# Tree attention as one pipeline over all items, with the causal mask as a GpSimd product

### Which function is being tuned?

```python
paths = sigmoid(x @ Wp + bp)            # 16 heads x depth 5
pq, pk = paths[..., :, None, :], paths[..., None, :, :]
agree = pq * pk + (1 - pq) * (1 - pk)
sim = cumprod(agree, axis=-1).sum(axis=-1) / 5
attn = softmax(where(causal_mask, -inf, sim), axis=-1)   # 2048 x 2048, causal
ctx = einsum('bhqk,bhkd->bhqd', attn, V)                 # then ctx @ Wo
x = layernorm(x + ctx @ Wo)
```

### What does the change do?

The causal matmul is gone; GpSimd multiplies the 128x128 diagonal block of the exponentials of four heads by a 0/1 triangle, and value products and adds of those tiles wait for it. Scores have three half-step buffers in PSUM in place of two, paid for by one bank each (not two) for numerators and denominators. ScalarE copies the numerators out of PSUM, VectorE takes the reciprocal, and GpSimd normalises in SBUF. Value products follow two steps after the scores. A group's denominators come after the value products of the third step after it, where they came in the middle of the fourth step after it. All engines run one sequence over all items: the loop body begins four steps into an item and ends four steps into the next.

```diff
-            pool.memset(core.causal[:], 0.0).then_inc(made, 1)
+            pool.memset(core.causal[:], 1.0).then_inc(made, 1)
...
-            pool.affine_select(out=core.causal[:], in_=core.causal[:], compare_op=ALU.is_ge, fill=CAUSAL,
-                               base=0, pattern=[[-1, P]], channel_multiplier=1).then_inc(made, 1)
+            pool.affine_select(out=core.causal[:], in_=core.causal[:], compare_op=ALU.is_ge, fill=0.0,
+                               base=0, pattern=[[1, P]], channel_multiplier=-1).then_inc(made, 1)
...
         stored = Steps(sem("ctxT_stored"), QC)
         scored = Steps(sem("scored"), 2 * len(STEPS))
         exped = Steps(sem("exped"), 2 * len(STEPS))
+        masked = Steps(sem("diagonal_masked"), NT * QC)
         pv_done = Steps(sem("pv_done"), len(STEPS))
+        num_kept = Steps(sem("numerators_kept"), QC)
         summed = Steps(sem("probs_summed"), len(GROUPS))
         den_done = Steps(sem("den_done"), len(GROUPS))
+        inverted = Steps(sem("den_inverted"), QC)
         normed = Steps(sem("ctx_normed"), QC)
         chain = sem("attention_chain")
-        NUM, DEN = (4, 5), (6, 7)
-        LAG, DEN_LAG = 1, 3
+        HALVES, NUM, DEN = 3, 6, 7
+        LAG, DEN_LAG, AHEAD = 2, 3, 4
         psum = core.psum
         block = stack.enter_context(nc.Block())
...
         def group_of(n):
             qc, kt = STEPS[n]
             return GROUPS.index((qc, kt // NT))
+        def last_of(qc):
+            return STEPS.index((qc, NT * (qc + 1) - 1))
+        def places(n, u):
+            first_bank = 2 * ((2 * n + u) % HALVES)
+            return psum[:, first_bank:first_bank + 2, :]
+        def run(eng, at):
+            for n in range(AHEAD):
+                at(0, n, False)
+            with eng.Fori(0, ITEMS - 1) as j:
+                for n in range(AHEAD, len(STEPS) + AHEAD):
+                    at(j, n, True)
+            for n in range(AHEAD, len(STEPS) + AHEAD):
+                at(ITEMS - 1, n, False)
         @block.sync
         def _(sp):
...
                 qc, kt = STEPS[n]
                 q0 = first(qc, kt)
+                half = 2 * n + u
                 if kt == 0 and u == 0:
                     pe.wait_ge(loaded[qc], (j + 1) * (16 * LOADS))
-                pe.wait_ge(exped.sem, exped.part(j, 2 * n + u - 1))
-                for h in (2 * u, 2 * u + 1):
-                    diagonal = kt >= NT * qc
-                    last = nc.tensor.matmul(psum[:, h, q0:CH], keyT[:, kt // NT, h, (kt % NT) * P:(kt % NT + 1) * P],
-                                            queryT[:, qc, h, q0:CH], start=True, stop=not diagonal)
-                    if diagonal:
-                        last = nc.tensor.matmul(psum[:, h, q0:q0 + P], core.causal[:], core.identity16[:],
-                                                start=False, stop=True)
+                pe.wait_ge(exped.sem, exped.part(j, half - 1 if half < 2 else half - 2))
+                to = places(n, u)
+                for e in range(2):
+                    h = 2 * u + e
+                    last = nc.tensor.matmul(to[:, e, q0:CH], keyT[:, kt // NT, h, (kt % NT) * P:(kt % NT + 1) * P],
+                                            queryT[:, qc, h, q0:CH], start=True, stop=True)
                 last.then_inc(scored.sem, 1)
             def weigh(j, n):
                 qc, kt = STEPS[n]
                 q0 = first(qc, kt)
                 p = probs[group_of(n) % 2][kt % NT]
-                pe.wait_ge(exped.sem, exped.part(j, 2 * n + 2))
+                if q0 or kt == NT * qc:
+                    pe.wait_ge(masked.sem, masked.part(j, kt + 1))
+                else:
+                    pe.wait_ge(exped.sem, exped.part(j, 2 * n + 2))
                 if kt == 0:
-                    pe.wait_ge(normed.sem, normed.part(j, qc - 1))
+                    pe.wait_ge(num_kept.sem, num_kept.part(j, qc))
                 for h in range(4):
-                    last = nc.tensor.matmul(psum[32 * h:32 * h + 32, NUM[qc % 2], q0:CH],
+                    last = nc.tensor.matmul(psum[32 * h:32 * h + 32, NUM, q0:CH],
                                             value[:, kt // NT, kt % NT, 32 * h:32 * h + 32],
                                             p[:, h, q0:CH], start=(kt == 0), stop=(kt == NT * (qc + 1) - 1))
                 last.then_inc(pv_done.sem, 1)
             def denominators(j, g):
                 qc, k = GROUPS[g]
+                if k == 0:
+                    pe.wait_ge(inverted.sem, inverted.part(j, qc))
                 pe.wait_ge(summed.sem, summed.part(j, g + 1))
                 for h in range(4):
-                    last = nc.tensor.matmul(psum[32 * h:32 * h + 32, DEN[qc % 2], :], core.ones[:, 0:32],
+                    last = nc.tensor.matmul(psum[32 * h:32 * h + 32, DEN, :], core.ones[:, 0:32],
                                             probs[g % 2][0][:, h, :], start=(k == 0), stop=(k == qc))
                 last.then_inc(den_done.sem, 1)
-            with pe.Fori(0, ITEMS) as j:
-                for n in range(len(STEPS) + LAG):
-                    if n < len(STEPS):
-                        scores(j, n, 0)
-                    g, late = divmod(n - DEN_LAG, NT)
-                    if late == 0 and 1 <= g < len(GROUPS):
-                        denominators(j, g - 1)
-                    if n < len(STEPS):
-                        scores(j, n, 1)
-                    if n >= LAG:
-                        weigh(j, n - LAG)
-                denominators(j, len(GROUPS) - 1)
+            def at(j, n, more):
+                if n < len(STEPS):
+                    scores(j, n, 0)
+                    scores(j, n, 1)
+                elif more:
+                    scores(j + 1, n - len(STEPS), 0)
+                    scores(j + 1, n - len(STEPS), 1)
+                w = n - LAG
+                if 0 <= w < len(STEPS):
+                    weigh(j, w)
+                elif w >= len(STEPS) and more:
+                    weigh(j + 1, w - len(STEPS))
+                g, late = divmod(n - DEN_LAG - (NT - 1), NT)
+                if late == 0 and 0 <= g < len(GROUPS):
+                    denominators(j, g)
+            run(pe, at)
         @block.scalar
         def _(act):
             exped.start(act)
-            with act.Fori(0, ITEMS) as j:
-                for n, (qc, kt) in enumerate(STEPS):
-                    q0, g = first(qc, kt), group_of(n)
-                    if kt % NT == 0:
-                        act.wait_ge(den_done.sem, den_done.part(j, g - 1))
-                    for u in range(2):
-                        act.wait_ge(scored.sem, scored.part(j, 2 * n + u + 1))
-                        nc.scalar.activation(probs[g % 2][kt % NT][:, 2 * u:2 * u + 2, q0:CH],
-                                             psum[:, 2 * u:2 * u + 2, q0:CH], ACT.Exp,
-                                             scale=1.0 / DEPTH).then_inc(exped.sem, 1)
+            num_kept.start(act)
+            def exps(j, n, u):
+                qc, kt = STEPS[n]
+                q0, g = first(qc, kt), group_of(n)
+                if kt % NT == 0 and u == 0:
+                    act.wait_ge(den_done.sem, den_done.part(j, g - 1))
+                act.wait_ge(scored.sem, scored.part(j, 2 * n + u + 1))
+                nc.scalar.activation(probs[g % 2][kt % NT][:, 2 * u:2 * u + 2, q0:CH], places(n, u)[:, :, q0:CH],
+                                     ACT.Exp, scale=1.0 / DEPTH).then_inc(exped.sem, 1)
+            def keep_numerators(j, qc):
+                act.wait_ge(stored.sem, stored.part(j, qc - 1))
+                act.wait_ge(pv_done.sem, pv_done.part(j, last_of(qc) + 1))
+                nc.scalar.activation(ctxT[qc % 2][:], psum[:, NUM, :], ACT.Copy).then_inc(num_kept.sem, 1)
+            def at(j, n, more):
+                for u in range(2):
+                    if n < len(STEPS):
+                        exps(j, n, u)
+                    elif more:
+                        exps(j + 1, n - len(STEPS), u)
+                    if u == 0:
+                        for qc in range(QC):
+                            if n == last_of(qc) + LAG:
+                                keep_numerators(j, qc)
+            run(act, at)
+        @block.gpsimd
+        def _(pool):
+            normed.start(pool)
+            masked.start(pool)
+            def mask(j, n):
+                qc, kt = STEPS[n]
+                q0 = first(qc, kt)
+                pool.wait_ge(exped.sem, exped.part(j, 2 * n + 2))
+                block = probs[group_of(n) % 2][kt % NT][:, :, q0:q0 + P]
+                nc.gpsimd.tensor_tensor(block, block, bc(core.causal[:].rearrange("p (a q) -> p a q", a=1), [P, 4, P]),
+                                        ALU.mult).then_inc(masked.sem, 1)
+            def normalise(j, qc):
+                pool.wait_ge(num_kept.sem, num_kept.part(j, qc + 1))
+                pool.wait_ge(inverted.sem, inverted.part(j, qc + 1))
```

(72 more changed lines are left out.)

### What does the profiler show before the change?

The page is one execution under the profiler, slowest core; times in us unless marked ns, Lnnn a source line. Parts: engine busy times, 40 slices in busy tenths (PEclk is TensorE's granted clock), DMA queues, the critical chain, the costliest instruction groups (busy, mean ns, idle before and its releaser), DMA issues. The chain is left out here.

```text
span 1963.2 us, 31322 instructions
## 1 busy us (share of the span) xinstructions
PE 1780.8 (91%) x10965; PEld 813.9 (41%) x11006; DVE 1410.8 (72%) x1631; ACT 1033.9 (53%) x1198; POOL 270.0 (14%) x324
## 2 busy tenths in 40 slices
PE   7888599999999999999779999898899699999997
PEld 5666322222222222222245555555554444444443
DVE  3877378788887887788534855765676578888885
ACT  1655377777787777777222222323222256655654
POOL 2220000000000000000012211312211112322223
PEclk9999799999999999999889999999999899999999
DMA  7564464150514314150101101101100201111110
GB/s 245 172 198 130 131 164 92 38 118 11 123 40 88 85 48 93 36 139 15 53 25 47 68 22 46 67 21 46 68 22 0 65 22 43 48 48 43 43 43 33
DMA packets 122134, 139.31 MB, mean 71 GB/s; under 512 B 13131, under 2 KB 86859, under 8 KB 122085
## 3 DMA queue, kind: packets, MB, share of 16 engines
q1 hardware_dynamic: 118245, 126.07, 22.8%
q0 software_dynamic: 3840, 12.59, 2.2%
HBM read 96.68 MB, written 41.94 MB: 71 GB/s over the span
## 5 line engine op out<-in xcount | busy, mean ns | idle before, releaser
L780 ACT ACTIVATE probs<-psum 128x1024 f32<-128x1024 f32 (+3 forms) x640 | 544.0, 895 | 172.9 <-PE psum L730 97.9
L801 DVE TENSOR_TENSOR probs<-probs,probs 128x2048 f32<-128x2048 f32 (+3 forms) x240 | 447.4, 1864 | 139.3 <-ACT probs L780 82.0
L727 PE MATMUL psum<-queryT,keyT 128*128 128x512 f16 (+3 forms) x1280 | 337.0, 352 | 37.8 <-ACT probs L780 21.4
L742 PE MATMUL psum<-probs,value 128*32 128x512 f32 (+3 forms) x2560 | 299.2, 541 | 0.0
L727 PEld LDWEIGHTS psum<-queryT,keyT 128*128 128x128 f16 x1280 | 98.1, 97 | 404.7 <-ACT probs L780 273.5
L1363 PE MATMUL psum<-ternaryT,xqT 128*128 128x512 bf16 x992 | 236.5, 382 | 3.4 <-ACT xqT L1414 1.8
L1216 DVE TENSOR_TENSOR soft<-psum,cap 128x1232 f32<-128x1232 f32 x32 | 46.1, 1440 | 136.8 <-PE psum L1089 135.5
L1363 PEld LDWEIGHTS psum<-ternaryT,xqT 128*128 128x128 bf16 x1024 | 98.1, 99 | 109.2 <-issue 3.0
L393 PE MATMUL psum<-w_vz,xT 128*128 128x296 f32 x512 | 134.0, 415 | 5.9 <-ACT xT L471 5.9
L1126 ACT ACTIVATE softT<-psum 77x2048 f32<-77x2048 f32 x32 | 59.8, 1869 | 140.5 <-PE psum L1093 140.5
L1144 POOL TENSOR_TENSOR rstd<-moments,eps 128x4 f32<-128x4 f32 x16 | 3.2, 200 | 903.4 <-DVE moments L1196 903.4
(11 more groups left out here) (122 smaller groups left out, 2277.6 us busy)
## 6 DMA issues: line engine op xcount, KB each, us to landing
keyT<-feat_d SPq DMA_DIRECT2D x128, 128.0 KB, 3.3
queryT<-feat_d SPq DMA_DIRECT2D x64, 256.0 KB, 4.9
xs<-in_x SPq DMA_DIRECT2D x8, 1024.0 KB, 6.0
v_d<-vs SPq DMA_DIRECT2D x32, 256.0 KB, 6.0
feat_d<-featT SPq DMA_DIRECT2D x8, 1024.0 KB, 4.4
value<-v_d SPq DMA_DIRECT2D x32, 256.0 KB, 5.4
ctxT_d<-ctxT SPq DMA_DIRECT2D x32, 256.0 KB, 2.4
tree_ctxT<-ctxT_d SPq DMA_DIRECT2D x8, 1024.0 KB, 5.2
```

Of the source, the lines that this page charges most:

```text
L727: last = nc.tensor.matmul(psum[:, h, q0:CH], keyT[:, kt // NT, h, (kt % NT) * P:(kt % NT + 1) * P], queryT[:, qc, h, q0:CH], start=True, s ...
L742: last = nc.tensor.matmul(psum[32 * h:32 * h + 32, NUM[qc % 2], q0:CH], value[:, kt // NT, kt % NT, 32 * h:32 * h + 32], p[:, h, q0:CH], s ...
L780: nc.scalar.activation(probs[g % 2][kt % NT][:, 2 * u:2 * u + 2, q0:CH], psum[:, 2 * u:2 * u + 2, q0:CH], ACT.Exp, scale=1.0 / DEPTH).then ...
L801: ins = nc.vector.tensor_tensor(p[0][:, :, q0:CH], p[0][:, :, q0:CH], p[t][:, :, q0:CH], ALU.add)
```

### What were the times without the change?

| | |
|---|---|
| median of 3 runs | 1964.78 us (1964.36 to 1968.24) |
| profiled execution, span | 1963.2 us |
| first and last start of the value products (L742) | 251.5 and 951.0 us |
| first and last start of the denominators' products (L751) | 261.8 and 952.1 us |
| PE, DVE, ACT, POOL busy over the span | 91%, 72%, 53%, 14% |
| PE, DVE, ACT busy in 475 to 550 us | 71.71, 59.58, 58.39 of 75 us |
| granted TensorE clock in 475 to 550 us | 1.00 |

### Faster or slower?

Slower: a run takes 4.1% more time than it did.

The changed kernel takes 2047.86 us (median of 4, 2046.44 to 2052.18) against 1965.92 us before: 1.0413 times, 95% interval 1.0396 to 1.043, or 82 us slower. The last start of the denominators' products moved from 952.1 to 1032.6 us and the first stayed at 261: the whole loss, some 81 us, lies in tree attention.

The account below looks back on a forecast made before the run. TensorE was taken to set the pace in tree attention, only just. From 1964.8 us, 53 came off (matmuls 29, full groups 14, diagonal 10) and 36 back for late sums: about 1948, with late masks 1950 us; range 1912 to 1998.

Parts of the forecast that it names:

- 2 us for late masks: Tree attention: masks arriving late for their value products take back a little, moving about 1948 to 1950 us.
- The likeliest case: Whole kernel: 1950 us, faster than before, chance of faster 0.53; late masks take back only a little.
- the strongest way to the other side: Tree attention: GpSimd's products stop VectorE's adds, 20.8 us per item, some 5 remaining, about 1990 us; four chances in ten.
- Late sums: Full groups with the reciprocal between second and third add: TensorE waits some 1.5 us, three times in 8 items, 36 us.
- The pipeline's own gain: Third score buffer and missing drain: 48 full groups from 9.20 near 8.9 us (14 us), 32 diagonal ones some 10 us.
- The causal matmuls' price (29 us): Tree attention on TensorE: removing 512 causal matmuls, an estimated 0.056 us each, saves 29 us in all.
- ScalarE's copy did fit: Tree attention: ScalarE's new copy of the numerators was claimed to fit its slack, with no cost given.

### Why was the prediction wrong?

The forecast was 1950 us, faster; measured were 2047.86 us against 1965.92 us, outside the range (1912 to 1998) and on the other side.

The main cause is the mask's move to GpSimd: it is worth 64 of the 82 us lost. With the causal matmul put back on TensorE and all else as changed, the kernel took 1983.63 us. With the normalisation on VectorE and the denominators one step later, the same swap was worth 81 us (2012.95 against 1932.08 us). The other 17 us are what late sums cost beyond the pipeline's own gain: with the mask on TensorE, nothing on GpSimd and the sums in time, the kernel was 36 us faster than before. GpSimd's product reads two SBUF tensors, and so do VectorE's adds; in the cases followed in the timeline the one that came second was held. An add of 1024 elements that met a mask took 2.09 us, undisturbed 1.23 us; a normalisation that started 0.23 us into an add ended 1.12 us after it. With every wait kept, but fills that only write in place of GpSimd's masks and normalisations, adds of 2048 were back at 2279 ns (2489 in the changed kernel) and the kernel at 1975.01 us. The Trainium skill, "SBUF — State Buffer", section "Who interferes with whom", states that a VectorE instruction with two SBUF inputs contends with a GpSimd one that reads SBUF, not with one that only writes it: both halves agree with these runs.

Point by point:

- **The step that failed: 2 us for late masks.** The likeliest case gave masks that arrive late for their value products 2 us; the mask's move cost 64 us net of the causal matmuls that it saved. The collision was named as the strongest way to the other side, at four chances in ten and about 1990 us, so what failed is first which case was likeliest, and then its price. The price counted the products' own time on VectorE (20 products of 1.04 us per item, less its slack). What it missed: a mask took 1.26 us at best and 1.28 in the median, not 1.04; a held one up to 3.22 us; and a held mask is on TensorE's path, since the value product behind it waits, 64.7 us in all.
- **Masks queued behind normalisations.** Of those 64.7 us, 41.5 are eight waits, one in each item, of 3.61 to 6.46 us: a normalisation that waits for its reciprocal and is then held by an add stands ahead of the masks in GpSimd's program. Each of the eight was followed by value products of 1.93 or 1.94 us in place of 1.06. The prediction has no such queue. It is not the whole of the mask's cost: with the normalisation on VectorE and the denominators one step later no wait for a mask was longer than 1.9 us, but there were 56 of them, 69.0 us together, and the mask still cost 81 us.
- **Collision and wait do not simply add up.** Products that nobody waits for (the kernel is then without a causal mask) gave 1987.09 us, waits for fills that do not collide 1975.01 us, both together 2047.86 us. Taking away either one recovers 61 to 73 us of a loss of 82. A kernel of this schedule with no mask at all was not run, so how much each costs alone is not measured.
- **Late sums: the place was right, the price too small.** The prediction gave back 36 us for sums that come 1.5 us late where the reciprocal stands between the second and third add of a group, three times in an item. With the mask on TensorE and the normalisation on GpSimd, an item had three waits of 1.91 to 2.47 us and one of 0.16, and all items together 50.9 us. On a kernel with nothing on GpSimd in this stage, bringing the denominators one step later, which also puts the reciprocal behind the third add, took the time from 2010.67 to 1932.08 us, 79 us, and the granted clock of the stage from 0.97 to 1.00.
- **TensorE's clock had no term.** In the changed kernel the granted clock was 0.95 over the 780 us of the stage, against 1.00 before; an estimate from these two, 5% of 780, makes that some 39 us at most. One followed case, with nothing on GpSimd: after a wait of 2.67 us for a sum, value products of 1.07 us took 1.94 us at a granted clock of 0.50, the 1.2 GHz level in place of 2.4, and the turn lost 1.6 us beyond the wait.
- **The pipeline's own gain was real.** The prediction gave it 24 us (14 in full groups, 10 on the diagonal). With the sums in time and the mask still on TensorE it was 36 us against the kernel before.
- **The causal matmuls' price (29 us) was not measured by a run**, since none removed them without putting something on GpSimd. The trace of before agrees with it: one causal matmul started at 326.71 us and the score behind it at 326.77, others 0.05 to 0.06 us apart as well. The 64 to 81 us of the mask's move are net of this price.
- **ScalarE's copy did fit**: its busy time in the stage was 541.90 us before and 541.80 us after with 32 copies in it, and in the changed kernel no wait of TensorE's matmuls ended on a copy.

### What carries over to other kernels?

Before moving a product to an idle GpSimd, look at what VectorE reads at that moment: here two-input adds out of SBUF and GpSimd products that read SBUF held each other, and an engine that the profile showed idle was no free engine. Price work on a third engine between a producer and TensorE with the longest hold it can meet (here an add of 2.29 us before 1.28 us of its own; 3.22 us was measured), not with its mean, and look at what stands ahead of it in that engine's program. When a pipeline is deepened, compare for each engine the time between when its input is there and when its output is wanted, group by group; an instruction that falls into one such stretch only once per chunk (the reciprocal, 3.36 us) was enough to stop TensorE, and one stop of 2.67 us cost 1.6 us more in slow matmuls behind it.

### What did the runs show of the hardware that was not expected?

- A GpSimd product of 512 f32 elements per partition took 1.26 us at best in tree attention, where both inputs have many values per row; the product of before with one value per row took 1.04 us.
- After a stall of a few us TensorE's granted clock was sometimes at its lower level, and sometimes not. In the changed kernel it was 0.50 from 471.4 to 474.0 us, right after 4.84 us of standing; value products ran 1.94 us a set, and 1.06 us again by 480.18 us. With the mask back on TensorE, the same wait of 2.47 us in two items running was followed by denominators' products of 1.07 us in one and of 1.93 us in the next. Over the stage the clock was 0.95 in the changed kernel, and 1.00 in the one with nothing on GpSimd and the denominators one step later.
- VectorE's and GpSimd's holds go both ways: adds of 1024 rose from 1225 to 2089 ns on average beside products that nothing depended on, and those products took 2058 ns on average, 1264 at best.
